# Sums in rounds of two steps, at places written into the order of work

## The edit

`WORK` is written anew. It now also holds `+`, one round of sums over two row steps, and `t`, the turning of the last block of unit sums. All engines walk through the string. There are 38 rounds in it, and the remaining two stand where the last group stood. Of the 48 unit steps ScalarE has 29 instead of 33, and GpSimd 19 instead of 15. The turned sums of the last block are copied out of PSUM by VectorE instead of ScalarE. The chunks of the pair matrices are stored in the new order of the steps.

```diff
-WORK = ("012rrr34r5rrrrrrrr6rrrrrrr7rrrrrrr8ssrsrrsr9rsrrsrrsrArsrsrrBsrrsrrsrrCsrrsrrsrrDsrrsrrEsrsrrrsgF"
-        "sggsrgrsgrsrgsgrsrgsgrsgrsgrsgrsgrsgsgrrrrrrrr")
+WORK = ("012rrr3+4rr5rrrrr++++rrrr6+rrrrr+++7rrrr+rrrrr8++rsrsr+ssrr9++rssrr+srrAsr++rrsrrB+++srrr+rssrs+Cs"
+        "rrr+srgrDrr++srrrE+rrgrr+sgsr+gggs+rrsrg+Fgrgr+gssr+sr+rrgrs+rggr+sggr+srrsg+rgsgtgrs")
...
-GROUP = 4
-GROUPS = len(ROW_STEPS) // GROUP
+ROUND = 2
+NROUNDS = len(ROW_STEPS) // ROUND
...
-            act.wait_ge(z_rows_made, 1)
-            nc.scalar.activation(z_t[:, ROW_BLOCKS, :], t_ps[:, :], COPY).then_inc(z_rows_copied, 1)
...
-                    dve.wait_ge(summed, (k - PROD_SLOTS) // GROUP + 1)
+                    dve.wait_ge(summed, (k - PROD_SLOTS) // ROUND + 1)
...
+                elif kind == "t":
+                    dve.wait_ge(z_rows_made, 1)
+                    nc.vector.tensor_copy(z_t[:, ROW_BLOCKS, :], t_ps[:, :]).then_inc(z_rows_copied, 1)
...
-            def sum_group(q):
-
-                pe.wait_ge(prod_done, GROUP * (q + 1))
...
+            def sum_round(q):
+
+                pe.wait_ge(prod_done, ROUND * (q + 1))
...
+                for k in range(ROUND * q, ROUND * (q + 1)):
...
+            for kind in WORK:
+                if kind in "rsg":
+                    contract(g)
+                    g += 1
+                elif kind == "+":
+                    sum_round(q)
+                    q += 1
+                elif kind == "t":
+                    turn_units()
+                else:
+                    arrive(int(kind, 16))
...
-            sum_group(GROUPS - 1)
+            for late_round in range(q, NROUNDS):
+                sum_round(late_round)
```

More of the change, by code:

```diff
@@ L42 @@
 UNIT_PAIRS = 4 * UNIT
-WORK = ("012rrr34r5rrrrrrrr6rrrrrrr7rrrrrrr8ssrsrrsr9rsrrsrrsrArsrsrrBsrrsrrsrrCsrrsrrsrrDsrrsrrEsrsrrrsgF"
-        "sggsrgrsgrsrgsgrsrgsrgrsgrsgrsgrsgrsgsgrrrrrrrr")
+WORK = ("012rrr3+4rr5rrrrr++++rrrr6+rrrrr+++7rrrr+rrrrr8++rsrsr+ssrr9++rssrr+srrAsr++rrsrrB+++srrr+rssrs+Cs"
+        "rrr+srgrDrr++srrrE+rrgrr+sgsr+gggs+rrsrg+Fgrgr+gssr+sr+rrgrs+rggr+sggr+srrsg+rgsgtgrs")
 def row_steps_of(c):
@@ L60 @@
 for _kind in WORK:
+    if _kind in "+t":
+        continue
     if _kind == "r":
@@ L93 @@
 ROUND_AT = tuple(sum(ROUNDS[:g]) for g in range(BLOCKS + 1))
-LAST_GROUP = tuple(-(-ROUND_AT[g + 1] // 2) - 1 for g in range(ROW_BLOCKS))
+LAST_ROUND = tuple(ROUND_AT[g + 1] - 1 for g in range(ROW_BLOCKS))
 BLOCK_UNITS = 8
@@ L134 @@
 DVE_COPIES = 8
-TURN_Z_AT = NSTEPS - 6
 READY_BLOCKS = tuple(g for g in range(BLOCKS) if g != ROW_BLOCKS - 1)
[L142 to L146, removed]
 def build(nc, ids, ids_hot, tables, kpairs, dense_rows, w1, b1, w2, b2, w3, out):
@@ L332, in reduce @@
                 last.then_inc(reduced[0], 1)
[L334 to L338, removed]
-            act.wait_ge(z_rows_made, 1)
-            nc.scalar.activation(z_t[:, ROW_BLOCKS, :], t_ps[:, :], COPY).then_inc(z_rows_copied, 1)
+            u = 0
+            for kind in WORK:
+                if kind == "s":
+                    reduce(u)
+                if kind in "sg":
+                    u += 1
+                elif kind not in "r+t" and int(kind, 16) < DVE_COPIES:
+                    copy_x(int(kind, 16))
             act.wait_ge(weights_in, 16 * (2 * BLOCKS + 3))
@@ L400, in finish_block @@
             def finish_block(g):
-                dve.wait_ge(summed, LAST_GROUP[g] + 1)
+                dve.wait_ge(summed, LAST_ROUND[g] + 1)
                 dve.wait_ge(dense_in[g], 16)
@@ L409, in _ @@
             nc.vector.memset(z_turned[0][:, :, :], 0.0).then_inc(z_turned_zeroed, 1)
[L410 to L416, removed]
-                        finish_block(b)
-                multiply(g)
+            g, q, complete = 0, 0, []
+            for kind in WORK:
+                if kind in "rsg":
+                    multiply(g)
+                    g += 1
+                    for b in complete:
+                        finish_block(b)
+                    complete = []
+                elif kind == "+":
+                    if q in LAST_ROUND[:-1]:
+                        complete = [LAST_ROUND.index(q)]
+                    q += 1
+                elif kind == "t":
+                    dve.wait_ge(z_rows_made, 1)
+                    nc.vector.tensor_copy(z_t[:, ROW_BLOCKS, :], t_ps[:, :]).then_inc(z_rows_copied, 1)
+                elif int(kind, 16) >= DVE_COPIES:
+                    copy_x(int(kind, 16))
             dve.wait_ge(units_added, 1)
@@ L500, in contract @@
                 last.then_inc(bil_done, 1)
-            def sum_group(q):
-                pe.wait_ge(prod_done, GROUP * (q + 1))
[L505 to L509, removed]
+            def sum_round(q):
+                pe.wait_ge(prod_done, ROUND * (q + 1))
+                if q - 1 in LAST_ROUND:
+                    pe.wait_ge(z_copied, LAST_ROUND.index(q - 1) + 1)
+                block = z_row(ROUND * q, 0, 0)[0]
+                s = q - ROUND_AT[block]
+                for k in range(ROUND * q, ROUND * (q + 1)):
                     for t in range(2):
@@ L527, in _, with turn_units @@
             pe.wait_ge(pick_ready, 1)
[L528 to L540, removed]
+            def turn_units():
+                wait_reduced(BLOCK_UNITS * BTILES)
+                wait_x(COUPLES - 1)
+                for b in range(BTILES):
+                    last = nc.tensor.transpose(t_ps[:, b * P:(b + 1) * P], z_turned[1][:, b, :], ident[:, :])
+                last.then_inc(z_rows_made, 1)
+            g, q = 0, 0
+            for kind in WORK:
+                if kind in "rsg":
+                    contract(g)
+                    g += 1
+                elif kind == "+":
+                    sum_round(q)
+                    q += 1
+                elif kind == "t":
+                    turn_units()
+                else:
+                    arrive(int(kind, 16))
             def sum_ready_blocks(n):
```

## The program it belongs to

```python
e = jnp.stack([tbl_0[ids[:, 0]], ..., tbl_31[ids[:, 31]]], axis=1)       # 512 x 32 x 64
p, q = e[:, row_idx, :], e[:, col_idx, :]                                # all pairs i < j
z = jnp.einsum('bpe,fpe,bpf->bp', p, kernel, q)                          # 512 x 496
h = jnp.concatenate([z, dense_ctx], axis=1)
h = jnp.maximum(h @ W_top1 + b_top1, 0.0)
h = jnp.maximum(h @ W_top2 + b_top2, 0.0)
y = h @ W_top3
```

## The kernel as it stood

| | us |
|---|---|
| time, median of 3 runs (236.68 to 238.33) | 237.88 |
| time of the profiled execution | 237.81 |
| span of the profiled execution | 236.0 |
| TensorE (PE) busy | 216.8 |
| VectorE (DVE) busy | 172.1 |
| GpSimd (POOL) busy | 150.9 |
| ScalarE (ACT) busy | 137.1 |
| last multiply of VectorE ends | 208.87 |

### Profiler output for the unedited kernel

One profiled execution on the slowest core, in us unless ns is written; L12 is line 12 of the kernel. 1 busy time (PEld: TensorE's weight loads), 2 busy tenths in 40 slices (PEclk: granted clock), 3 DMA queues, 4 the chain that ended last, 5 costly groups with the idle time before them and its releaser, 6 DMA issues.

```text
span 236.0 us, 3846 instructions
## 1 busy us (share of the span) xinstructions
PE 216.8 (92%) x1056; PEld 76.1 (32%) x1056; DVE 172.1 (73%) x168; ACT 137.1 (58%) x1073; POOL 150.9 (64%) x200
## 2 busy tenths in 40 slices
PE   0498898989997989989999999999999899999995
PEld 0133333323333333323333332322323233334441
DVE  0967751877876897898899889899898989841000
ACT  0201202001100899999999999999999999600122
POOL 3777777777777777777777720388988988600000
PEclk9999999999999999999999999999999999999999
DMA  6999414999211111111111100000000000000000
GB/s 204 324 314 358 139 31 136 351 363 359 45 24 28 29 27 26 29 27 27 28 28 27 27 18 0 1 4 0 1 0 0 4 1 1 0 3 0 0 0 0
DMA packets 9177, 17.62 MB, mean 75 GB/s; under 512 B 2770, under 2 KB 3414, under 8 KB 9156
## 3 DMA queue, kind: packets, MB, share of 16 engines
q1 hardware_dynamic: 4904, 12.43, 15.5%
q0 software_dynamic: 3328, 3.41, 6.7%
q10 hardware_dynamic: 924, 1.54, 2.1%
HBM read 17.37 MB, written 0.00 MB: 74 GB/s over the span
## 4 chain that ended last, share of the span: by engine, by line
PE 68%; POOL 14%; issue 8%; DVE 4%; DMA 4%; ACT 0%; DVEq 0%
PE bil L497 25%; PE bil L486 17%; PE z_ps L512 14%; POOL x_rows L246 14%; PE bil L544 4%; PE bil L573 3%; DMA x_rows<-tbl_dram,ids_sb 3%; DVE prod L393 2%; PE t_ps L452 2%; PE bil L566 1%; DMA ids_sb<-ids_dram 1%; DVE turned L383 1%; DVE x_t L398 1%; PE z_ps L559 0%; ACT prod L348 0%
## 5 line engine op out<-in xcount | busy, mean ns | idle before, releaser
L330 ACT ACTIVATE turned<-turned 128x64 f32<-128x64 f32 x528 | 125.9, 239 | 14.3 <-DVE turned L383 14.3
L246 POOL DMA_INDIRECT x_rows<-tbl_dram,ids_sb x104 | 102.1, 982 | 34.0 <-issue 31.4
L393 DVE TENSOR_TENSOR prod<-bil,x_t 128x1024 f32<-128x1024 f32 x80 | 94.2, 1214 | 19.6 <-PE bil L497 19.6
L330 ACT ACTIVATION_READ_ACCUMULATOR turned<-turned 128x1 f32 x528 | 98.1, 186 | 0.0
L497 PE MATMUL bil<-x_t,k_sb 64*128 64x512 f32 x320 | 81.4, 614 | 1.3 <-DVE prod L393 1.2
L383 DVE TENSOR_TENSOR turned<-bil,x_rows 128x1024 f32<-128x1024 f32 x48 | 57.0, 1215 | 6.7 <-PE bil L486 6.6
L261 POOL TENSOR_TENSOR turned<-turned 128x512 f32<-128x512 f32 (+4 forms) x75 | 45.5, 607 | 18.0 <-DVE turned L383 13.3
L486 PE MATMUL bil<-k_sb,x_t 64*128 64x512 f32 x192 | 50.3, 619 | 2.4 <-DVE x_t L398 2.4
L497 PEld LDWEIGHTS bil<-x_t,k_sb 64*128 64x128 f32 x320 | 27.6, 185 | 46.9 <-issue 19.7
L512 PE MATMUL z_ps<-prod,pick 128*32 128x512 f32 x320 | 38.5, 598 | 0.0
L319 ACT ACTIVATE x_t<-t_ps 128x512 f32<-128x512 f32 x8 | 4.8, 598 | 50.7 <-PE t_ps L441 27.8
(11 more groups left out here) (28 smaller groups left out, 30.9 us busy)
## 6 DMA issues: line engine op xcount, KB each, us to landing
k_sb<-kpairs_dram SPq DMA_DIRECT2D x16, 512.0 KB, 11.9
x_rows<-tbl_dram,ids_sb POOLq DMA_INDIRECT x104, 2.4
late<-ids_hot_dram SPq DMA_DIRECT2D x3, 512.0 KB, 7.2
late<-tbl_dram ACTq DMA_DIRECT2D x6, 224.0 KB
late<-w_dram SPq DMA_DIRECT2D x4, 256.0 KB
late<-dense_rows_dram SPq DMA_DIRECT2D x3, 256.0 KB, 5.2
w_sb<-w_dram SPq DMA_DIRECT2D x4, 128.0 KB
late<-tbl_dram ACTq DMA_DIRECT2D x6, 26.0 KB
```

The costliest lines, as they stand in the source:

```text
L246: nc.gpsimd.indirect_dma_start(x_rows[:, c, n, half * EMB:(half + 1) * EMB], None, tables[2 * k + half], bass.IndirectOffsetOnAxis(ap=ids_ ...
L330: last = nc.scalar.activation(products, products, COPY, accum_out=z_turned[block - ROW_BLOCKS + 1][:, b, row:row + 1])
L393: nc.vector.tensor_tensor(prod[:, k % PROD_SLOTS, :, :], bil[:, g % BIL_SLOTS, :, :], x, MULT).then_inc(prod_done, 1)
```

## Forecast, written ahead of the run

From about 70 us TensorE and VectorE were taken to pace each other, with long sums leaving VectorE idle. Regaining 8 us less 3 us of costs gives about 5 us, so 233.0 us, between 229.5 and 237.0 us.

## On the chip

Change in run time: -3.0%.

The kernel takes 230.6 us (median of 4 runs, 229.79 to 231.24) against 237.93 us of the kernel before (4 runs); the ratio is 0.9695, with a 95% interval of 0.967 to 0.972. The span of the profiled execution went from 236.0 to 228.0 us.

The account below looks back on a forecast made before the run.

Parts of the forecast that it names:

- halving each sum lets the three PSUM slots between TensorE and VectorE bridge VectorE's gap behind it: From about 70 us: halved sums no longer leave VectorE idle 0.75 us; 6 to 8 of 10.5 us come back.
- some 20 more switches: TensorE switching between sums and contractions: about 0.1 us each, 2 us, mostly hidden under VectorE.
- The sum of the terms: Whole kernel: 8 us regained less 3 us of costs, about 5 us gained.
- the new copy: VectorE's added copy, counted as a cost of about 0.7 us.
- 1 us at the end: Before the first layer: TensorE waits for the multiply of the last step, now a reduction's, about 1 us.
- GpSimd just in time: GpSimd's nineteen units need 68 us, start some 25 us earlier in the work, and end near 207 us.
- The feared case: GpSimd gets its first unit near 151 us, ends near 219 us; time about 240 us; no separate chance given.
- The wait behind the arrivals: Other steps between a table's arrival and first use remove TensorE's 1.61 us wait on VectorE's copy.

## Looking back

### Why the prediction was right in its direction and low in its size

The prediction was 233.0 us with 229.5 to 237.0 us; the time is 230.6 us.

**Main cause.** The kernel gained 7.3 us because VectorE's idle time, from the end of the look-ups to its last multiply, fell from 18.5 to 9.5 us, with 0.9 us given back behind it. This came from the new order of work, and with it from where the short sums (over two row steps instead of four) stand. By the traces they stand mostly in bunches of two to four where row steps are close and TensorE is the slower engine, and alone where units are frequent and VectorE is the slower one. With the same steps and the same division of the units, but each short sum at a regular place behind every second row step, the kernel took 237.0 us against 237.3 us of the kernel before, a gain of about nothing. Two conditions go with it: the sums must be short (the new order with sums over four steps: 236.4 us), and ScalarE must have 29 units instead of 33 (the new kernel with 33: 237.6 us). Each of the three, put back, takes 5.8 to 7.0 us of the gain, so these runs do not say which matters most. In the runs with long sums and with 33 units a part of the loss goes with TensorE's granted clock, which fell below 1.00 in some or all of them; the new kernel kept 1.00 in all four of its runs. Without the new order none does it: short sums in the old order 237.3 us, the division in the old order 239.6 us, both together in the old order 237.6 us. The parts do not add up. From 70 to 190 us of the kernel before, TensorE was busy 116.2, ScalarE 112.5 and VectorE 109.5 of 120 us, so behind each limit the next one stands close.

**That halving each sum lets the three PSUM slots between TensorE and VectorE bridge VectorE's gap behind it.** This step failed as it was put, and the forecast rested on it; that the time still fell into the range was partly luck, as short sums alone, in the old order, brought 0.6 us. The step holds only where about half of the steps or more are units: there, with short sums alone, VectorE's three 0.75 us gaps after 160 us are gone. With one unit to two row steps 0.28 us are left behind each of twice as many sums, 0.56 us for the old 0.75. Where only row steps stand, TensorE takes 2.91 us for two steps and the short sum behind them, and VectorE 2.35 us for the two multiplies, so 0.56 us of idle time is left each time.

**That some 20 more switches cost about 0.1 us each.** Both numbers were off. A burst is a number of sums with no contraction between them. The new string has 27 bursts where the old order had 19 (beside the last one in each), 8 more and not 20, because 38 rounds (each the sums of two row steps) stand in bunches. One more burst costs TensorE 0.33 us (5.49 us for four row steps and two rounds in one burst, twice 2.91 us in two). The product, 2.6 us, is near the forecast 2 us by chance. The price accounts for about half of what the regular places lost: 38 bursts are 11 more than the new string's, by estimate 11 times 0.33 us, 3.6 of 6.4 us; the rest was not traced to a cause. The Trainium skill's page "TensorEngine Tiling (Array Packing)", section "Key Properties", says that changing the tiling mode drains TensorE; contractions here use 64x128 tiles and the sums 128x32, and the 0.33 us agree with that in kind.

**The sum of the terms.** 6 to 8 us of the 10.5 us of idle time between 70 and 190 us were to come back; 6.5 us did (10.5 to 4.0), and the sum took the upper end, 8, which was 1.5 us too much. Then it took off 3 us, though the costs that it names, 2 us for switches, 0.7 us for the new copy and 1 us at the end, come to 3.7; how much of the switches it held for hidden it does not say. VectorE's remaining idle time holds the switches already, so that charge was taken twice, and VectorE's busy time grew by only 0.2 us with the copy in it. And the idle time outside that stretch was left out: it fell by another 2.5 us (8.0 to 5.5). Of this, 0.8 us came before 70 us, where sums now stand in bunches and a wait of 0.92 us for a gathered table is gone, and 1.7 us in the last steps, which are now mixed with units. So 6.5 and 2.5 us came back and 0.9 us was lost at the end, which is the 8.0 us that the span lost, within rounding, against a forecast of 5. For the end 1 us was charged, as TensorE's wait for the last multiply. That wait is 2.88 us, but nearly all of it lies ahead of the multiply's end; the stretch behind the last multiply grew by 0.9 us.

**GpSimd just in time.** It started at 137.45 us and ended its 19 units at 207.63 us, for a forecast of 207 us, and TensorE waited 0.46 us for it. The feared case, a start near 151 us and about 240 us, did not come, because the first unit for GpSimd was there before the last gather was issued. What the prediction missed is that the four units moved from ScalarE to GpSimd are not a neutral move. With them back on ScalarE, VectorE waits 5.7 us for it in the execution that was traced, as ScalarE's units take 3.84 us each without a gap. In the kernel before no such wait was to be seen, only ScalarE without a gap from 110 to 190 us.

**The wait behind the arrivals.** That the 1.61 us wait of TensorE for VectorE's copy before the first unit would go was right, and the one of 0.82 us at the next arrival went with it; no contraction waits for that copy any more. What the new distances between arrivals and uses are worth by themselves was not shown. The run with the short sums at regular places kept them and gained next to nothing. With each late arrival put right before its use the kernel took 252.4 us, but that goes further than the kernel before, which kept most of these distances.

### What to carry to other kernels

When two engines alternate as the slower one along a kernel, one grain does not suit the whole of it: bunch the small jobs of the engine where it is the slower one, since each further burst costs it time (0.33 us here), and spread them one by one where its partner is. An engine that is busy without a gap and holds nobody yet may be the next limit, as ScalarE was here; move work off it in the same change, or the gain turns into a wait on it. Put steps that use older data between the arrival of a tile and its first use, because the copy that makes it usable stands in a queue behind other work.

### What the hardware showed

TensorE's granted clock can fall in the midst of steady work, after short waits. With each arrival put right before its use, it was 0.57 in the 4 us that followed a wait of 2.15 us, and a sum of 8 matmuls took 1.93 us instead of 1.07, nearly twice as long, as at the lower of its two levels (1.2 and 2.4 GHz). The length of the wait does not tell it alone. In the same execution 12 matmuls behind a wait of 1.88 us took 4.54 us, where 12 at full speed took 2.74, and 4 behind a wait of 1.90 us took 1.13 us, which is full speed. The 2.88 us wait at the end of the new kernel's steps is followed by matmuls at full speed too (12 in 5.39 us, as the 12 of the kernel before in 5.42 us). Nor is it the same in every execution: with sums over four steps in the new order, four of ten runs had a mean granted clock of 0.990 to 0.993 and took 237.1 to 238.3 us, and the other six, at 0.998 or above, took 234.9 to 236.7 us. The Trainium skill's page "TensorE: Matmul & The Clock Gate", in its part 1, gives the same two levels and lets activity decide between them, which agrees with drops that follow waits.
